# A graph network's opening gather: which tiles go into the ring, which into the node-feature tile, and when

## The edit

Tiles 0 to 31 are gathered into the ring, ahead of `asrc_made`; tiles 32 to 63 go into `X` once `asrc_made` is up; tiles 64 to 95 take the ring slots of tiles 0 to 31, each quad of them when the quad in its slots has been summed; from tile 96 on, tile t waits for the quad of tile t - 32. The first four turns (of 16 tiles) of the sums are written out instead of the first two, in every pass and on every engine that runs them. The semaphore `ahead_in` becomes `aside_in`, and the landings that a ring slot counts begin with tile 0.

```diff
--- before.py
+++ after.py
@@ -59,6 +59,8 @@
 CREDIT = 4
 TURNS = T // TURN
 LAG = 2
+OPENING = 4
+ASIDE = range(2 * TURN, 4 * TURN)
 SLACK = 4
 SPAN = 16
 SPANS = NP // SPAN
@@ -415,13 +417,15 @@
         def turns(eng, turn):
 
             turn(0, None, None, 0, 0)
-            turn(1, None, (0, 0, 0), 0, 0)
-            pairs = (TURNS - LAG) // 2
+            turn(1, None, (0, 0, 0), 1, 0)
+            turn(2, (0, 0, 0), (1, 1, 0), 0, 1)
+            turn(3, (1, 1, 0), (2, 0, 1), 1, 1)
+            pairs = (TURNS - OPENING) // 2
             with eng.Fori(0, pairs) as r:
-                turn(2 * r + LAG, (2 * r, 0, r), (2 * r + 1, 1, r), 0, r)
-                turn(2 * r + LAG + 1, (2 * r + 1, 1, r), (2 * r + 2, 0, r + 1), 1, r)
-            for b in range(2 * pairs, TURNS - LAG):
-                turn(b + LAG, (b, b % 2, b // 2), (b + 1, (b + 1) % 2, (b + 1) // 2), b % 2, b // 2)
+                turn(2 * r + 4, (2 * r + 2, 0, r + 1), (2 * r + 3, 1, r + 1), 0, r + 2)
+                turn(2 * r + 5, (2 * r + 3, 1, r + 1), (2 * r + 4, 0, r + 2), 1, r + 2)
+            for i in range(OPENING + 2 * pairs, TURNS):
+                turn(i, (i - 2, i % 2, i // 2 - 1), (i - 1, 1 - i % 2, (i - 1) // 2), i % 2, i // 2)
 
         def dense_step(dense, j, k, last, first, added):
 
@@ -485,7 +489,7 @@
 
         def first_landings(quad):
 
-            return sum(t % FIRST_SLOTS // QUAD == quad for t in range(LAG * TURN, T))
+            return sum(t % FIRST_SLOTS // QUAD == quad for t in range(T) if t not in ASIDE)
 
         def five(q):
             return BASEK[0:1, bass.ds(q * 8, HALF)]
@@ -911,38 +915,51 @@
             pool.iota(iota_low, [[1, P]], base=0, channel_multiplier=0, allow_small_or_imprecise_dtypes=True).then_inc(sem("const"), 1)
 
 
-            for u in range(2):
-                pool.wait_ge(sem(f"group_stored{u}"), 8 * GROUPS)
-            pool.wait_ge(sem("x_kept"), 32)
-            pool.wait_ge(sem("cols_done"), 10)
-            pool.sem_inc(sem("turn"), 1)
-            pool.wait_ge(sem("handed"), HANDED["asrc_made"])
-            for t in range(LAG * TURN):
-                pool.indirect_dma_start(X[:, t * P:(t + 1) * P], None, tab[0][:, :],
-                                        bass.IndirectOffsetOnAxis(SRC[:, t:t + 1], 0)).then_inc(sem("ahead_in"), 16)
+            def gather_first():
+                for s, n in table_ready(0, km):
+                    pool.wait_ge(s, n)
+                    pool.sem_inc(sem("turn"), 1)
+                pool.wait_ge(sem("cols_done"), 10)
+                pool.sem_inc(sem("turn"), 1)
+                with pool.Fori(0, km) as k:
+                    kq = pool.snap(k * QUADS)
+                    for t in range(T):
+                        if t == 0:
+                            pool.wait_ge(sem("mm_done"), kq + 1)
+                            pool.sem_inc(sem("turn"), 1)
+                        if t == ASIDE.start:
+                            pool.wait_ge(sem("x_kept"), 32)
+                            pool.wait_ge(sem("handed"), HANDED["asrc_made"])
+                            pool.sem_inc(sem("turn"), 1)
+                        if t >= ASIDE.stop and t % QUAD == 0:
+                            held = t - FIRST_SLOTS if t >= ASIDE.stop + FIRST_SLOTS else t - ASIDE.stop
+                            pool.wait_ge(sem("mm_done"), kq + held // QUAD + 2)
+                            pool.sem_inc(sem("turn"), 1)
+                        at = bass.IndirectOffsetOnAxis(SRC[:, t:t + 1], 0)
+                        if t in ASIDE:
+                            x = t - ASIDE.start
+                            pool.indirect_dma_start(X[:, x * P:(x + 1) * P], None, tab[0][:, :], at).then_inc(sem("aside_in"), 16)
+                        else:
+                            slot = t % FIRST_SLOTS
+                            pool.indirect_dma_start(gathered(0, slot), None, tab[0][:, :], at).then_inc(sem(f"pair_in{slot // QUAD}"), 16)
 
             def gather(p):
-                slots, per = (FIRST_SLOTS, QUAD) if p == 0 else (SLOTS, 2)
                 for s, n in table_ready(p, km):
                     pool.wait_ge(s, n)
-                    pool.sem_inc(sem("turn"), 1)
-                if p == 0:
-                    pool.wait_ge(sem("cols_done"), 10)
                     pool.sem_inc(sem("turn"), 1)
                 if p == 5:
                     pool.wait_ge(sem("handed"), HANDED["key_made"])
                     pool.sem_inc(sem("turn"), 1)
                 with pool.Fori(0, km) as k:
                     kq = pool.snap((km * ORD[p] + k) * QUADS)
-                    ahead = LAG * TURN if p == 0 else 0
-                    for t in range(ahead, T):
-                        if t == ahead or t % QUAD == 0 and t >= ahead + slots:
-                            filled = (t - slots) // QUAD + 1 if t > ahead else 0
+                    for t in range(T):
+                        if t == 0 or t % QUAD == 0 and t >= SLOTS:
+                            filled = (t - SLOTS) // QUAD + 1 if t else 0
                             pool.wait_ge(sem("mm_done"), kq + filled + 1)
                             pool.sem_inc(sem("turn"), 1)
-                        slot = t % slots
+                        slot = t % SLOTS
                         pool.indirect_dma_start(gathered(p, slot), None, tab[p][:, :],
-                                                bass.IndirectOffsetOnAxis(SRC[:, t:t + 1], 0)).then_inc(sem(f"pair_in{slot // per}"), 16)
+                                                bass.IndirectOffsetOnAxis(SRC[:, t:t + 1], 0)).then_inc(sem(f"pair_in{slot // 2}"), 16)
 
             def scatter():
 
@@ -992,7 +1009,7 @@
                                    accum_op=ALU.add).then_inc(sem("unit_added"), 16)
                     pool.wait_ge(sem("unit_added"), nu * (16 * conv) + j * 16 + 16)
                     pool.sem_inc(sem("unit_taken"), 1)
-            gather(0)
+            gather_first()
             scatter()
             nu = unit_total(pool)
             unit_reg = window_regs(pool, "pool", 1)
@@ -2360,7 +2377,7 @@
                         if e % (QUAD if p == 0 else 2) == 0 and ahead is None:
                             pe.wait_ge(sem(f"pair_in{slot // (QUAD if p == 0 else 2)}"), landed)
                         if ahead == 0:
-                            pe.wait_ge(sem("ahead_in"), 16 * LAG * TURN)
+                            pe.wait_ge(sem("aside_in"), (k + 1) * (16 * len(ASIDE)))
                         if e == 0:
                             pe.wait_ge(sem("s_ready"), kr * (QUADS + AHEAD) + g + 1)
                             pe.wait_ge(sem("psum_free"), kq + g + 1)
@@ -2376,9 +2393,11 @@
                     def turn(i, last, first, u, r):
                         added = pe.snap(kq + TURN // QUAD * i + (CREDIT + SLACK // QUAD))
                         for j in range(TURN):
+                            aside = p == 0 and isinstance(i, int) and TURN * i in ASIDE
                             slot = u * TURN + j if p == 0 else j
-                            tile(4 * i + j // QUAD, j // QUAD, j % QUAD, slot, None if p == 0 and last is None else landed(slot, i if p else r), QUAD - 1,
-                                 TURN * i + j if p == 0 and last is None else None)
+                            use = i if p else r - 1 if later(r) else r
+                            tile(4 * i + j // QUAD, j // QUAD, j % QUAD, slot, None if aside else landed(slot, use), QUAD - 1,
+                                 TURN * i + j - ASIDE.start if aside else None)
                             dense_step(dense, j, k, last, first, added)
                             if p == 0 and j in SPAN_STEPS:
                                 x = SPAN_STEPS.index(j)
@@ -2386,7 +2405,7 @@
                     turns(pe, turn)
                     if p == 0:
                         last = (T - 1) % FIRST_SLOTS
-                        tile(QUADS - 1, 0, 0, last, landed(last, (T - 1) // FIRST_SLOTS - LAG * TURN // FIRST_SLOTS) - 16 * (QUAD - 1), 0)
+                        tile(QUADS - 1, 0, 0, last, landed(last, (T - 1) // FIRST_SLOTS - 1) - 16 * (QUAD - 1), 0)
                     else:
                         tile(QUADS - 1, 0, 0, 0, landed(0, TURNS) - 16, 0)
                     added = pe.snap(kq + QUADS + CREDIT)
```

## What the kernel has to compute

```python
h = relu(layernorm(x)); x = x + gat(h, src, dst, edge_attr)      # layer 0
h = relu(layernorm(x)); x = x + gcn(h, src, dst, edge_weight)    # layer 1
h = relu(layernorm(x)); x = x + sage3(h, src, dst)               # layer 2
h = relu(layernorm(x)); x = x + rgcn3(h, src, dst, edge_type)    # layer 3

def gat(x, ...):                 # 5000 nodes, 80000 edges sorted by dst
    h = x @ W
    alpha = leaky_relu((h @ att_src)[src] + (h @ att_dst)[dst] + (edge_attr @ W_edge) @ att_edge, 0.2)
    ex = exp(alpha - segment_max(alpha, dst)[dst])
    w = ex / (segment_sum(ex, dst)[dst] + 1e-16)
    return segment_sum(h[src] * w[:, None], dst) + bias

def gcn(x, ...):
    return segment_sum((x @ weight)[src] * edge_weight[:, None], dst) + bias
```

## The kernel as it stood

| | us |
|---|---|
| median of 3 runs | 6021.15 (6017.1 to 6021.71) |
| the profiled execution's own time | 6023.1 |
| its span in the trace | 6021.4 |
| PE busy | 4395.6 (73%) |
| DVE busy | 2814.0 (47%) |
| ACT busy | 1083.4 (18%) |
| POOL busy | 4101.7 (68%) |
| layer 0's ring gathers, line 944, x593: busy / idle just before | 588.4 / 207.8, of which "issue" 178.4 |
| share of line 944 in the chain that ended last | 21% |

### Profiler output for the unedited kernel

One profiled execution on the slowest core, in us unless ns is written; L12 is line 12 of the kernel. 1 busy time (PEld: TensorE's weight loads), 2 busy tenths in 40 slices (PEclk: granted clock), 3 DMA queues, 4 the chain that ended last, 5 costly groups with the idle time before them and its releaser, 6 DMA issues.

```text
span 6021.4 us, 93285 instructions
## 1 busy us (share of the span) xinstructions
PE 4395.6 (73%) x24058; PEld 3385.5 (56%) x24058; DVE 2814.0 (47%) x9919; ACT 1083.4 (18%) x2081; POOL 4101.7 (68%) x3656
## 2 busy tenths in 40 slices
PE   2457877666666665999998988888888888744444
PEld 1446555444444443898886666666666666533333
DVE  7987777777777776332224542222222222222222
ACT  2722111222222222111112331111110000000000
POOL 3267777688888886764444547777757777677777
PEclk7577667666666665999999998898876666655555
DMA  5633333355555556664446774454544444322222
GB/s 156 214 105 98 92 91 92 88 101 98 98 100 99 99 99 141 191 191 132 129 127 202 256 259 147 153 160 153 160 125 129 132 129 132 102 60 59 59 59 58
DMA packets 569637, 764.27 MB, mean 127 GB/s; under 512 B 87625, under 2 KB 468064, under 8 KB 558608
## 3 DMA queue, kind: packets, MB, share of 16 engines
q0 software_dynamic: 190256, 287.00, 22.1%
q1 hardware_dynamic: 327884, 422.38, 22.0%
q10 hardware_dynamic: 51334, 52.94, 2.6%
HBM read 526.51 MB, written 235.79 MB: 127 GB/s over the span
## 4 chain that ended last, share of the span: by engine, by line
PE 28%; POOL 26%; DMA 21%; issue 18%; DVE 6%; ACT 1%; DVEq 0%; POOLq 0%; SPq 0%; ACTq 0%
POOL ring L944 21%; DMA part<-ring,cur 12%; PE PS L2500 11%; PE PS L2370 6%; DMA ring<-tab_l3c,SRC 4%; POOL part L966 4%; PE PS L2411 3%; DMA ring<-tab_l3a,SRC 2%; PE PS L2637 2%; DMA ring<-tab_l3b,SRC 2%; PE PS L2401 1%; PE PS L2577 1%; PE PS L2579 1%; PE PS L2590 1%; DVE ACC_B L1754 0%
## 5 line engine op out<-in xcount | busy, mean ns | idle before, releaser
L2370 PE MATMUL PS<-QSEL,ring 128*128 128x64 f32 x7436 | 1436.9, 346 | 766.2 <-DMA ring<-tab_l3c,SRC 343.4
L2370 PEld LDWEIGHTS PS<-QSEL,ring 128*128 128x128 f32 x7436 | 1339.8, 256 | 1051.1 <-issue 609.2
L966 POOL DMA_INDIRECT part<-ring,cur x625 | 1013.6, 1622 | 226.7 <-issue 162.7
L944 POOL DMA_INDIRECT ring<-tab_l3b,SRC x625 | 593.3, 949 | 226.6 <-issue 214.1
L944 POOL DMA_INDIRECT ring<-tab_l3a,SRC x625 | 593.5, 950 | 214.9 <-issue 199.9
L944 POOL DMA_INDIRECT ring<-tab_l3c,SRC x625 | 591.5, 946 | 213.7 <-issue 185.0
L944 POOL DMA_INDIRECT ring<-tab_l,SRC x593 | 588.4, 992 | 207.8 <-issue 178.4
L2335 PE MATMUL PS<-ACC_B 128*128 128x320 f16 x2568 | 593.5, 396 | 61.6 <-DVE ACC_B L1754 61.0
L1794 DVE TENSOR_TENSOR ACC_B<-ACC_B,PS 128x128 f32 (+1 forms) x314 | 80.1, 255 | 1136.0 <-PE PS L2370 1136.0
L2432 PE MATMUL PS<-SCR,SEL 128*32 128x128 f32 x1250 | 275.5, 401 | 424.8 <-DVE SCR L1830 413.5
L2411 PE MATMUL PS<-XM,SCR 128*128 128x512 f32 x960 | 566.7, 722 | 0.0
(11 more groups left out here) (493 smaller groups left out, 6500.9 us busy)
## 6 DMA issues: line engine op xcount, KB each, us to landing
ring<-pairs_d SPq DMA_DIRECT2D x60, 1280.0 KB, 6.3
pairs_d<-ACC_B ACTq DMA_DIRECT2D x320, 160.0 KB, 1.8
SCR<-pairs_d SPq DMA_DIRECT2D x40, 1280.0 KB
SCR<-in_src SPq DMA_DIRECT2D x128, 320.0 KB
tab_l3a<-SCR SPq DMA_DIRECT2D x40, 1024.0 KB, 4.3
tab_l3b<-SCR SPq DMA_DIRECT2D x40, 1024.0 KB
ACC_A<-pairs_d SPq DMA_DIRECT2D x20, 1280.0 KB
tab_l3c<-SCR SPq DMA_DIRECT2D x40, 512.0 KB
```

The costliest lines, as they stand in the source:

```text
L944: pool.indirect_dma_start(gathered(p, slot), None, tab[p][:, :], bass.IndirectOffsetOnAxis(SRC[:, t:t + 1], 0)).then_inc(sem(f"pair_in{slo ...
L966: pool.indirect_dma_start(part_d[m][:, :], bass.IndirectOffsetOnAxis(cur[:, s:s + 1], 0), ring[:, s, 0:D], None, compute_op=ALU.add).then_ ...
L2370: ins = mm(PS[:, s, ch * QWIN:(ch + 1) * QWIN], rows, hot, start=e == 0 and ch == 0, stop=e == end, skip_group_check=True)
```

## A guess before measuring

The prediction took GpSimd's gather queue, not the matrix work, to bound the opening pass. Its sum was 6021 - 5 (tile 96 sooner) + 3 (logit loop delay) = 6019 us; it predicted 6018 us, range 6009 to 6029.

## Timing with the edit

New time over old: 0.9983, so close to no change.

The changed kernel takes 6007.22 us (median of 22 runs, 5998.91 to 6014.18) against 6017.42 us for the kernel before in the same series (22 runs, 6011.69 to 6021.71): a ratio of 0.9983, 95% interval 0.9976 to 0.9989, so 10 us faster, with 6 to 14 us inside the interval. The profiled execution took 6000.49 us, its span 5998.8 us. The two traces therefore differ by 22.6 us, more than twice the timed gain; which part of that is the change's has to be told stage by stage. So kernels of different series are compared by their ratios.

What follows compares the result with a forecast made beforehand.

Steps and rivals of the forecast that it cites:

- the step that failed: Opening pass: 68 tiles summed by about 426 us, so tile 96 starts then instead of 431.3, gaining 5 us.
- 31 us sooner, of which the ring leaves little: Opening pass: tile 64 starts near 358 us, 31 us sooner, but the 32-tile ring makes tile 96 wait; 5 us remain.
- The step on the logit loop: Logit loop: nine chunks share DMA engines with the 32 gathers, 0.3 us delay each, 3 us in all.
- The rival of the forecast: Logit loop: nine chunks each land 2 us later, 18 us lost against 5 gained, 6034 us; slower given 0.09.

## Review

### Why the prediction was wrong

The forecast was 6018 us, in 6009 to 6029, most likely within 0.2% of the kernel before; the time is 6007.2 us, 10 us below the kernel before in the same runs. That is within 0.2%, as forecast, but outside the range, and three times the 3 us that separate the forecast from the 6021 us it started from (by the terms of its sum, 6021 - 5 + 3 = 6019, the gain is 2 us). Two things add up in the 11 us between forecast and time. The kernel before took 6017.4 us in these runs, not 6021.2, which makes 3.7 us; the rest, 7 us, is gain that the forecast didn't have. Taken from 6021.2 us, the measured gain gives 6011 us, inside the range: that the time fell outside owes something to chance, the size of the gain doesn't.

**The main cause of the measured gain: the order in which ring slots come free.** Before, tiles 32 to 63 lay in the ring and tile 64 waited until nine quads (four tiles each) had been summed, 33.5 and 36.0 us after the first product in two traces. Changed, the ring holds tiles 0 to 31, which are summed first, and tile 64 goes out when the first quad is done, 3.1 us after the first product. GpSimd's gathers, one in 1.29 us, set the pace of this pass in every trace, so what they gain at its start the pass gains. With the changed order kept but every gather held back behind the logit loop, the kernel took 5998.8 us, a ratio of 0.9977 (0.9968 to 0.9986). With the early gathers kept and only the old release restored, it took 6009.8 us, 0.9998 (0.9989 to 1.0007): the gain gone. So the order is needed for all of the gain. Its size depends on a second part of the change, the turns written out, as the step that failed shows.

**The step "31 us sooner, of which the ring leaves little": right in its mechanism.** Tile 64 was issued 30 us sooner, counted from the first product. Tile 96 can't be fetched before tile 64's quad has been summed, and GpSimd stood 21.4 us for it, in a kernel where it had no such wait before. Most of what the first release won is given back at the next one.

**The step that failed: how soon tile 96 is released.** The forecast took the rate of the sums from the trace of before: 68 tiles summed by 426 us, 71 us after the first product, hence a gain of 5 us. Measured are 66.9 and 68.3 us in two traces of the changed kernel, against 76.0 and 77.6 in two of the kernel before, so some 9 us of gain; at the last gather of the pass it was 10.6 us. The rate was read from turns that ran in a loop, and the change writes out turns 2 and 3, the very turns that sum tiles 32 to 63. The diff showed this, and the forecast gave it no term. With VectorE alone put back into its loop, the changed kernel issued tile 96 after 71.3 us, the number of the forecast, and its last opening gather came at 752.8 us after the first product instead of 747.9 us; it was timed at 0.9993 (0.9984 to 1.0002).

What differs in the looped turn can be seen on VectorE's queue. The rows are of the one-hot instruction of each quad; first the kernel before, 390 to 425 us, then the changed one, 395 to 428 us. "DVEq" is VectorE's sequencer.

```profile
L1781 DVEq FUSED_REGOPS  x8: 75/82/82, 392.0 to 424.6; - x8
```

```profile
L1798 DVEq FUSED_REGOPS  x1: 82/82/82, 425.8 to 425.8; - x1
```

In the loop, the column of each quad is computed in registers ahead of the instruction, 82 ns a time; written out, it is a constant. Counted over all lines from the sum of the ninth quad to that of the seventeenth, the queue holds 118 such register operations, 7.9 us in all, in each of the three traces with VectorE's turns looped, and 90, 5.5 us, in each of the five with them written out. The timeline of VectorE in the kernel before has gaps; the single line behind it is the changed kernel's counterpart of its last one:

```profile
397.46 0.43 DVE L1783 TENSOR_TENSOR QSEL<-SCR,WGT 128x256 f32<-128x256 bf16 x1
398.62 0.22 DVE L1792 TENSOR_TENSOR XM<-XM,PS 128x64 f32 x1 [0.73 <-PE PS L2372]
...
401.36 0.74 DVE L1752 TENSOR_SCALAR ACC_B<-ACC_B 128x128 f16<-128x128 f16 x4 [0.52 <-issue]
```

```profile
404.49 0.74 DVE L1769 TENSOR_SCALAR ACC_B<-ACC_B 128x128 f16<-128x128 f16 x4 [0.16 <-issue]
```

The changed kernel has 0.16 us where the kernel before has 0.52 us ahead of the same group. (The 0.73 us is a wait for TensorE, which doesn't come again in the second trace of the kernel before.) The eight quads took 36.0 and 35.3 us in two traces of the kernel before, 32.3 and 32.4 in two of the changed one, 3 to 4 us less. That the loop on VectorE makes the difference is shown by the kernel in which it alone was put back, with 35.3 us. That it does so by register work is argued from the 2.3 us that this work is longer. TensorE's granted clock may have a part in it in the first four of these quads, where it was 0.73 to 0.83 with the loop and 0.89 to 0.92 without in all traces but one. In the last four it was 0.90 in all traces of both kernels, and there 17.7 us against 16.4 remain. That the written-out turns alone, in the old order, took 6009.1 us, 0.9995 (0.9986 to 1.0004), fits: there GpSimd waits for the ninth quad, ahead of the faster ones, and from then on sets the pace itself. The written-out turns pay only with the new order.

**The step on the logit loop: right size, wrong reason.** Forecast were 3 us of delay by the 32 gathers that now run beside it. Measured from its first to its last product: 121.1 and 121.5 us with them, 118.9 to 119.4 us without, so 2.2 us. The forecast put it on chunk loads that land later and stall ScalarE. ScalarE's waits for chunks did grow, from 11.9 us to 15.1 and 18.4 us in two traces of the changed kernel, but the loops of these two differ by only 0.4 us, for VectorE, not ScalarE, fills the loop. Here are the windows of 182 to 224 us, in which the 32 gathers run in the changed kernel (busy time and count of PE, PEld, DVE, ACT, POOL, then clock, DMA share, GB/s), first before, then changed:

```profile
182.00:224.00 42.00, 26.69 (x675) 24.20 (x675) 42.00 (x154) 39.65 (x54) 0.00 (x0) 0.50 0.49 175
```

```profile
182.00:224.00 42.00, 25.94 (x646) 23.23 (x647) 42.00 (x146) 37.02 (x52) 30.59 (x32) 0.50 0.62 214
```

VectorE is busy for 42.00 of 42.00 us in both, yet gets through 146 instructions instead of 154. One kind of them is stretched, the one-hot compare on bf16, here for the same stretch before and changed:

```profile
L1598 DVE TENSOR_SCALAR SCR<-XM,part x18: 365/366/370, 183.4 to 221.9; 128x640 bf16<-128x640 bf16 x18
```

```profile
L1615 DVE TENSOR_SCALAR SCR<-XM,part x18: 371/513/560, 182.2 to 223.0; 128x640 bf16<-128x640 bf16 x18
```

The durations of neighbouring instructions overlap, so what the loop loses is read from one start to the next. Here is the compare with its successor, first before, then changed:

```profile
202.08 0.36 DVE L1598 TENSOR_SCALAR SCR<-XM,part 128x640 bf16<-128x640 bf16 x1
202.37 0.35 DVE L1577 TENSOR_TENSOR SCR<-iotaL,XM 128x200 f32<-128x200 f32 x1
```

```profile
201.71 0.56 DVE L1615 TENSOR_SCALAR SCR<-XM,part 128x640 bf16<-128x640 bf16 x1
202.19 0.35 DVE L1594 TENSOR_TENSOR SCR<-iotaL,XM 128x200 f32<-128x200 f32 x1
```

Over this stretch the mean from the start of a compare to the next start is 293 ns before and 419 ns in the changed kernel, 2.3 us more for the 18 of them, the size of the delay. After the gathers it is 292 ns again, and in the kernel whose gathers were all held back it is 292 ns in the same stretch. So the gathers beside it stretch this instruction. The Trainium skill, SBUF — State Buffer, section "Who interferes with whom", states that VectorE's `tensor_scalar` can enter modes in which it takes a port pair that it shares with GpSimd, and that whichever comes second waits. The traces agree in this: the `TENSOR_REDUCE` of the same loop, which by that section never contends, takes 271 ns to the next start with and without gathers. That the port is the cause isn't shown by a run of its own.

**The sum with the measured terms**, in trace time, the last gather of the pass counted from the first product: the release order with VectorE looped 5.7 us (752.8 against the mean of 759.0 and 757.9), VectorE's written-out turns on top 4.9 us (752.8 to 747.9), the logit loop -2.2 us: 8.4 us. Timed were 10.2 us, with 6 to 14 inside the interval. The rest isn't told apart from the scatter of the runs. The 5 us of the forecast were thus about right for the release order, and the term that it put at nothing, the written-out turns, measured 4.9 us.

**The rival of the forecast**, 18 us lost in the logit loop by nine chunks that each land 2 us later, didn't come about: the loop lost 2.2 us.

### What to carry to other kernels

When gathered tiles lie in two places, give the slots that are to be reused to the tiles that are consumed first; filling them earlier is worth nothing if the engine that fills them waits at the next release. Where the diff also changes the form of the code that a rate was read from (a loop written out, constants in place of registers), that rate is a term of its own and mustn't be taken over from the old trace. And where two single traces differ by more than the timed medians, compare marks counted from a common event, and take a second trace of each.

### What the runs showed of the hardware

The same turns cost VectorE more in a loop than written out: eight quads took 35.3 to 36.0 us looped, and written out 31.9 to 32.4 us in four traces and 34.4 us in a fifth, in whose first half the granted clock of TensorE was 0.69. At a like clock four quads took 17.7 us looped and 16.4 to 16.8 us written out. And GpSimd's indirect gathers lengthened a bf16 `TENSOR_SCALAR` of VectorE, from its start to the next start, from 293 to 419 ns on average, while the gathers themselves kept their length, 944 ns at the median. The recorded duration of that instruction is a poorer measure: without any gather its median was 366 ns in one trace of the kernel before and 402 ns in the other, with 293 and 292 ns to the next start in both.
